# Projection units moved ahead of a turn of normalized rows, and row maxima negated on GpSimd

### Which function is being tuned?

```python
x = x + 0.5 * ffn(layernorm(x), gate, up, down)      # silu(x Wg^T) * (x Wu^T), then Wd^T; M = 1792
# attention, 32 heads of 16:
qkv = layernorm(x) @ qkv_w + qkv_b                   # 512 -> 1536
q, k = rope(q), rope(k)
scores = q @ k.T / sqrt(16) + (1 - causal) * MASK_VAL
probs = softmax(scores)
x = x + (probs @ v) @ out_w + out_b
x = x + 0.5 * ffn(layernorm(x), gate, up, down)
```

### Which lines change?

Five q and k units stand in QKV_PLAN before the first turn of normalized upper rows, where there were three; the other turns follow one unit each, the last behind the first unit of v. The negation and splitting of the row maxima goes from VectorE (a multiplication and a fused multiply-subtract, straight into f16) to GpSimd (a multiplication into a new fp32 buffer, a copy to f16, a subtraction); VectorE keeps the maximum over the two column halves. The turn of the lower maxima of the next group comes three score tiles later. The later projection units begin at bank 3 of their five instead of bank 0, the first scores wait only for the last users of their own banks, and the wait for all of v and its padding goes to the first product with v. The padding (two memsets of v_ext) comes earlier in GpSimd's queue, and the additions of the output bias there come behind the lower negation.

```diff
--- before.py
+++ after.py
@@ -140,6 +140,7 @@
 
 
         max_rows = [at(f"max_rows{half}", (178, 176)[half], [2 * GH, HALF], F16) for half in range(2)]
+        neg_scaled = at("neg_scaled", 179, [P, 2, HT, GH], F32)
         out_bias = at("out_bias", 162, [P, E], F32)
         stack_q = [at(f"stack_q{n}", kib, [P, 2, S], F16) for n, kib in enumerate((0, 16, 28))]
         stack_k = [at(f"stack_k{n}", kib, [P, 2, S], F16) for n, kib in enumerate((8, 116, 36))]
@@ -367,10 +368,10 @@
 
             return "kq"[i % 2], i % 8 // 2, i // 8
 
-        QKV_PLAN = [("qk", 0), ("qk", 1), ("qk", 2)]
-        for i in range(HT):
-            QKV_PLAN += [("norm", HT + i), ("qk", 3 + i)]
-        QKV_PLAN += [("qk", 7)] + [("v", st) for st in range(HT)]
+        QKV_PLAN = [("qk", i) for i in range(5)]
+        for i in range(3):
+            QKV_PLAN += [("norm", HT + i), ("qk", 5 + i)]
+        QKV_PLAN += [("v", 0), ("norm", ST - 1)] + [("v", st) for st in range(1, HT)]
         QKV_LOW = len([item for item in QKV_PLAN if item[0] != "norm"])
         QKV_PLAN += [("qk", 8), ("qk", 9), ("v", 4), ("qk", 10)]
         leading = [("max", 0, n) for n in range(NMAX)]
@@ -395,7 +396,7 @@
                 while k < len(work) and (sum(cost[:k]) * sum(columns) < sum(cost) * sum(columns[:n + 1])):
                     side.append(work[k])
                     k += 1
-                    if k == NMAX_LOW + 3:
+                    if k == NMAX_LOW + 6:
                         side.append(("max_rows", g + 1, 0))
                 if n == (0 if g > 0 else HT - 1):
                     side.insert(1, ("max_rows", g, 1))
@@ -435,7 +436,7 @@
         def qkv_slot(item):
 
             k = [other for other in QKV_PLAN if other[0] in ("qk", "v")].index(item)
-            return k, 2 + k % 6 if k < QKV_LOW else (k - QKV_LOW) % 5
+            return k, 2 + k % 6 if k < QKV_LOW else (k - QKV_LOW + 3) % 5
 
         def wait_apart(eng, signal, count):
 
@@ -789,13 +790,35 @@
                 pool.tensor_tensor(qk_lo[i % 3][:, :], turned[i % 3][:, :], qk_hi[i % 3][:, :], ALU.subtract
                                    ).then_inc(qk_lo_ready, 1)
 
+            def negate_max(g, half):
+
+                k = 2 * g + half
+                if half == 0:
+                    pool.wait_ge(side_taken["dve"], side_count(("max", g, NMAX_LOW - 1)))
+                    top_of_row = maxima[:, 0, 0:HT, :]
+                else:
+                    pool.wait_ge(row_max_step, g + 1)
+                    top_of_row = row_max[:, :, :]
+                if g > 0:
+                    pool.wait_ge(side_taken["act"], side_count(("max_rows", g - 1, half)))
+                pool.tensor_scalar(neg_scaled[:, half, :, :], top_of_row, -1.0 / ROW_UNIT, 0.0, ALU.mult, ALU.add
+                                   ).then_inc(neg_max_ready, 1)
+                pool.wait_ge(neg_max_ready, 3 * k + 1)
+                pool.tensor_copy(neg_max[:, half, :, :, 0], neg_scaled[:, half, :, :]).then_inc(neg_max_ready, 1)
+                pool.wait_ge(neg_max_ready, 3 * k + 2)
+                pool.tensor_tensor(neg_max[:, half, :, :, 1], neg_scaled[:, half, :, :], neg_max[:, half, :, :, 0], ALU.subtract
+                                   ).then_inc(neg_max_ready, 1)
+
             by_cosine(0)
             for i in range(1, QK_UNITS):
                 by_cosine(i)
+                if i == QK_UNITS - 1:
+                    negate_max(0, 0)
                 rope_lo(i - 1)
+                if i == HT:
+                    pool.memset(v_ext[:, :, :, D:D + 1], 1.0).then_inc(v_padded, 1)
+                    pool.memset(v_ext[:, :, :, D + 1:32], 0.0).then_inc(v_padded, 1)
             rope_lo(QK_UNITS - 1)
-            pool.memset(v_ext[:, :, :, D:D + 1], 1.0).then_inc(v_padded, 1)
-            pool.memset(v_ext[:, :, :, D + 1:32], 0.0).then_inc(v_padded, 1)
 
             for kind, g, *rest in ATTEND:
                 if kind == "score" and DIAG[rest[0]]:
@@ -805,8 +828,10 @@
                     wait_apart(pool, exp_done, 2 * NPV * g + 2 * n + pair + 1)
                     pool.affine_select(out=tile, in_=tile, compare_op=ALU.is_ge, fill=0.0, base=0,
                                        pattern=[[0, 2], [1, P]], channel_multiplier=-1).then_inc(diag_masked, 1)
-                if kind == "score" and 1 <= g <= KT and rest == [HT + 1, 1]:
-                    c = g - 1
+                if kind == "max" and (g, rest[0]) != (0, NMAX_LOW - 1) and rest[0] in (NMAX_LOW - 1, NMAX - 1):
+                    negate_max(g, int(rest[0] == NMAX - 1))
+                if kind == "max" and 2 <= g <= KT + 1 and rest[0] == NMAX_LOW - 1:
+                    c = g - 2
                     pool.wait_ge(out_bias_loaded, 16)
                     for st in (2 * c, 2 * c + 1):
                         pool.tensor_tensor(xres[:, st, :], xres[:, st, :], out_bias[:, :], ALU.add).then_inc(bias_added, 1)
@@ -1181,30 +1206,19 @@
                 item = ("max", g, n)
                 st, c, width, heads = MAX_TILES[n]
                 dve.wait_ge(side_ready, SIDE_AT[item] + 1)
+                if n == 0 and g > 0:
+                    dve.wait_ge(neg_max_ready, 6 * g - 5)
+                if n == NMAX_LOW and g > 0:
+                    dve.wait_ge(row_max_step, g)
                 dve.tensor_reduce(maxima[:, c // BANK, st, heads[0]:heads[-1] + 1:2],
                                   ps[:, side_bank(item), 0:len(heads) * width].rearrange("p (j n) -> p j n", n=width),
                                   AX.X, ALU.max).then_inc(side_taken["dve"], 1)
-                if n in (NMAX_LOW - 1, NMAX - 1):
-                    negate_max(g, int(n == NMAX - 1), side_count(item))
-
-            def negate_max(g, half, taken):
-
-                k = 2 * g + half
-                dve.wait_ge(side_taken["dve"], taken)
-                if half == 0:
-                    top_of_row = maxima[:, 0, 0:HT, :]
-                else:
-                    top_of_row = row_max[:, :, :]
+                if n == NMAX - 1:
+                    dve.wait_ge(side_taken["dve"], side_count(item))
+                    if g > 0:
+                        dve.wait_ge(neg_max_ready, 6 * g - 2)
                     dve.tensor_tensor(row_max[:, :, :], maxima[:, 0, HT:ST, :], maxima[:, 1, HT:ST, :], ALU.max
                                       ).then_inc(row_max_step, 1)
-                    dve.wait_ge(row_max_step, g + 1)
-                if g > 0:
-                    dve.wait_ge(side_taken["act"], side_count(("max_rows", g - 1, half)))
-                dve.tensor_scalar(neg_max[:, half, :, :, 0], top_of_row, -1.0 / ROW_UNIT, None, ALU.mult
-                                  ).then_inc(neg_max_ready, 1)
-                dve.wait_ge(neg_max_ready, 2 * k + 1)
-                dve.scalar_tensor_tensor(neg_max[:, half, :, :, 1], top_of_row, -1.0 / ROW_UNIT, neg_max[:, half, :, :, 0],
-                                         ALU.mult, ALU.subtract).then_inc(neg_max_ready, 1)
 
             dve.wait_ge(squares_summed, 1)
             dve.tensor_reduce(norm_squared[:, 0:1], ps[:, 2, 0:KT + 1], AX.X, ALU.add).then_inc(norm_taken, 1)
@@ -1512,7 +1526,7 @@
             def turn_max_rows(g, half):
 
                 item = ("max_rows", g, half)
-                pe.wait_ge(neg_max_ready, 2 * (2 * g + half) + 2)
+                pe.wait_ge(neg_max_ready, 3 * (2 * g + half) + 3)
                 wait_side_bank(item)
                 for t in range(HT):
                     ins = pe.matmul(ps[0:2 * GH, side_bank(item), t * P:(t + 1) * P],
@@ -1550,10 +1564,11 @@
                         pe.wait_ge(max_rows_in[half], 64 * (g + 1))
                     if e >= 2:
                         pe.wait_ge(exp_done, e - 1)
-                    elif pair == 0:
-                        pe.wait_ge(qk_biased, QK_UNITS)
-                        pe.wait_ge(v_taken, ST)
-                        pe.wait_ge(v_padded, 2)
+                    else:
+                        for bank in (2 * pair, 2 * pair + 1):
+                            last, n_last = [other for other in QKV_PLAN if other[0] in ("qk", "v")
+                                            and qkv_slot(other)[1] == bank][-1]
+                            pe.wait_ge(qk_biased if last == "qk" else v_taken, n_last + 1)
                     for j in range(2):
                         rows = slice(j * SLOT, j * SLOT + KB)
                         ins = pe.matmul(ps[:, 2 * pair + j, c:HALF], stack_k[g % 3][rows, pair, kt * P:(kt + 1) * P],
@@ -1565,7 +1580,10 @@
                     half, kt = PV_STEPS[n]
                     c = first_col(half, kt)
                     step = NPV * g + n
-                    if kt == 0 and 2 * g + half > 0:
+                    if step == 0:
+                        pe.wait_ge(v_taken, ST)
+                        pe.wait_ge(v_padded, 2)
+                    elif kt == 0:
                         pe.wait_ge(ctxT_taken, 2 * g + half)
                     if DIAG[n]:
```

### Where does the old version spend its time?

How to read it: one execution, slowest core, us unless ns; L and a number is a source line. 1 busy time by engine, 2 the same in 40 slices (tenths; PEclk the granted TensorE clock), 3 DMA queues, 4 the chain that set the end, 5 groups by cost and what they waited for, 6 DMA issues and landing times.

```text
span 919.1 us, 13284 instructions
## 1 busy us (share of the span) xinstructions
PE 835.3 (91%) x4876; PEld 588.9 (64%) x4876; DVE 548.5 (60%) x901; ACT 447.4 (49%) x587; POOL 330.5 (36%) x344
## 2 busy tenths in 40 slices
PE   0799898999989899988899889997989999999997
PEld 0588787877778687633433343432768888888885
DVE  5877888877346676867988888990461111112232
ACT  6867777776516132325777777878221111111110
POOL 5787888879910354610432342222010000000000
PEclk9899999999999999967999999999899999999999
DMA  7433444335247021303110111000202222234555
GB/s 187 145 114 138 161 160 158 139 144 206 111 176 242 12 80 47 104 13 94 37 33 5 36 36 33 6 1 2 93 0 92 92 92 92 91 98 152 204 188 183
DMA packets 38539, 91.86 MB, mean 100 GB/s; under 512 B 12478, under 2 KB 21438, under 8 KB 31308
## 3 DMA queue, kind: packets, MB, share of 16 engines
q1 hardware_dynamic: 38460, 91.01, 29.1%
q10 hardware_dynamic: 16, 0.01, 0.0%
HBM read 62.29 MB, written 28.45 MB: 99 GB/s over the span
## 4 chain that ended last, share of the span: by engine, by line
PE 60%; DVE 19%; ACT 7%; issue 6%; POOL 5%; DMA 1%; SPq 0%; DVEq 0%; POOLq 0%; ACTq 0%
DVE maxima L1184 8%; PE ps L1350 7%; PE ps L1351 7%; PE ps L1352 7%; PE ps L1574 6%; PE ps L1501 5%; PE ps L1368 4%; PE ps L1370 4%; PE ps L1369 4%; PE ps L1559 2%; ACT lines L850 2%; DVE ps L1055 2%; DVE ps L1051 2%; POOL w_scaled L698 2%; PE ps L1584 1%
## 5 line engine op out<-in xcount | busy, mean ns | idle before, releaser
L1184 DVE TENSOR_REDUCE maxima<-ps 128x1 f32<-128x512 f32 (+3 forms) x320 | 184.3, 630 | 29.8 <-PE ps L1507 19.6
L982 ACT ACTIVATE probs<-ps,qk_unscale 128x1024 f32<-128x1024 f32 (+1 forms) x192 | 164.2, 899 | 72.6 <-PE ps L1559 70.9
L1350 PE MATMUL ps<-xT_hi,wT 128*128 128x512 f32 x448 | 180.6, 403 | 11.7 <-DVE wT L1063 5.8
L1351 PE MATMUL ps<-xT_hi,wT 128*128 128x512 f32 x448 | 177.7, 397 | 0.0
L1352 PE MATMUL ps<-xT_lo,wT 128*128 128x512 f32 x448 | 177.6, 396 | 0.0
L1071 DVE TENSOR_TENSOR hid<-silu_g,ps 128x512 f32<-128x512 f32 (+1 forms) x56 | 38.3, 685 | 137.9 <-PE ps L1352 137.1
L806 POOL TENSOR_SCALAR_AFFINE_SELECT probs<-probs 128x256 f32<-128x256 f32 x128 | 51.5, 407 | 184.6 <-ACT probs L982 184.5
L1501 PE MATMUL ps<-stack_k,stack_q 48*128 48x512 f16 (+3 forms) x384 | 109.0, 350 | 7.1 <-DVE maxima L1184 4.8
L1350 PEld LDWEIGHTS ps<-xT_hi,wT 128*128 128x128 f32 x448 | 86.2, 192 | 32.4 <-DVE wT L1063 8.6
L864 ACT ACTIVATE silu_g<-ps 128x512 f32<-128x512 f32 x56 | 33.2, 592 | 136.2 <-PE ps L1352 136.1
L1352 PEld LDWEIGHTS ps<-xT_lo,wT 128*128 128x128 f32 x448 | 86.1, 192 | 18.7
(11 more groups left out here) (131 smaller groups left out, 1360.0 us busy)
## 6 DMA issues: line engine op xcount, KB each, us to landing
wT<-weights_split SPq DMA_DIRECT2D x35, 1024.0 KB, 4.7
weights_split<-wT SPq DMA_DIRECT2D x21, 1024.0 KB, 3.9
codes<-in_L_ffn_gate_q SPq DMA_DIRECT2D x14, 256.0 KB, 3.3
codes<-in_L_ffn_up_q SPq DMA_DIRECT2D x14, 256.0 KB, 3.8
codes<-in_L_ffn_down_q SPq DMA_DIRECT2D x14, 256.0 KB, 3.1
raw_w<-in_L_attn_qkv_w SPq DMA_DIRECT2D x4, 768.0 KB, 6.2
stack_q<-qk_rows SPq DMA_DIRECT2D x42, 64.0 KB
stack_k<-qk_rows SPq DMA_DIRECT2D x42, 64.0 KB
```

The costliest lines, as they stand in the source:

```text
L982: act.activation(probs[step % 3][pair][:, :, c:HALF], ps[:, 2 * pair:2 * pair + 2, c:HALF], ACT.Exp, scale=qk_unscale[:, 1:2]).then_inc(ex ...
L1184: dve.tensor_reduce(maxima[:, c // BANK, st, heads[0]:heads[-1] + 1:2], ps[:, side_bank(item), 0:len(heads) * width].rearrange("p (j n) -> ...
L1350: pe.matmul(bank, w[0], xT_hi[:, kt, cols], start=kt == 0, stop=False)
L1351: pe.matmul(bank, w[1], xT_hi[:, kt, cols], start=False, stop=False)
```

### How fast was the old version?

| what | us |
|---|---|
| median of 3 runs (lowest, highest) | 920.08 (919.88, 920.57) |
| the profiled execution, its own time | 920.82 |
| its span in the trace | 919.1 |
| busy: TensorE, VectorE, ScalarE, GpSimd | 835.3, 548.5, 447.4, 330.5 |
| first two bias evictions of projection units start at | 309.12, 311.78 |
| attention, 430 to 645: start of the second lower negation (L1206) in three groups with a bias addition | 481.45, 511.87, 542.32 |
| start of the reductions that follow it in two groups without one | 572.91, 600.96 |
| 303 to 650: TensorE's weight loads for score tiles waited for VectorE's maxima | 71.9 (126 times) |

### Did it help?

The edit cost 2.0% of the run time.

The changed kernel takes 938.47 us (median of four runs, 937.82 to 940.96); the kernel before, measured beside it, takes 919.98 us. The ratio is 1.0205, with a 95% interval of 1.0189 to 1.0220. 909 us was forecast, with a range of 901 to 916 us; the change goes the other way, by 18.5 us.

What follows compares the result with a forecast made beforehand. The prediction saw TensorE pausing for VectorE at the start of the projections and VectorE as the engine others wait for in attention. Gains of 5 + 5 + 1 = 11 us gave 909 us, range 901 to 916 us.

Steps and rivals of the forecast that it cites:

- the removal of two negations from VectorE: Attention, lower half: 1.6 us leave VectorE's queue in each of four groups, about 0.4 us in three others.
- The way to the other side: Rotation backlog eats the early gain, GpSimd holds upper turns and masks 1 us longer in seven groups: 924 us; slower: 0.07.
- the 0.5 us a turn: Attention, upper half: GpSimd's three dependent steps make TensorE wait some 0.5 us longer; counted as even against negations leaving VectorE.
- Attention without the block: Attention: of 6.4 + 1.2 us of negations leaving VectorE, 5 us gained, as TensorE idles only 1 to 2 us a group.
- Five units ahead of the turn: Start of projections: two more units fill TensorE's 3.75 us pause; of about 7 us with clock, 5 us gained.
- The earlier padding: Padding of the values, together with looser waits before the first scores: perhaps 1 us gained.

### Why was the prediction wrong?

**The place of the bias block: the step that failed.** The prediction counted the removal of two negations from VectorE and has no term for GpSimd's block of bias additions and weight splits, as if it stood where it did before. The change had also moved this block: it is hung on the last lower row-maximum tile of the next group, and that tile stands between the two scores of the group's fourth step. So 4.4 us of work (2.49 + 0.61 + 1.26) came ahead of the last diagonal mask of the lower half in GpSimd's queue, in four groups. TensorE stood 4.49 us before the product that needs the mask, and was then granted only 1.2 GHz from 495 to 501 us. The four groups grew from 30.1 to 34.5 us on average. This is the main cause of the outcome: with the block alone put back behind the mask, the changed kernel took 914.18 us instead of 938.47 us, and each group 27.83 us. The block's new place costs 24 us, and without it the change is faster than the kernel before (ratio 0.9939, interval 0.9909 to 0.9969).

**The way to the other side.** The prediction's rival had GpSimd hold masks and turns, 1 us in seven groups, because of the negation, and ended at 924 us. The mechanism (a mask behind other work in an ordered queue) was right, the work and the size were not: the negation is 0.8 us with its gaps and holds little, the block is 4.4 us. With the block put back TensorE waited 2.9 us for masks from 430 to 650 us, as in the kernel before, and 3.4 us in seven times for GpSimd's negation, which is about the 0.5 us a turn that the prediction allowed for.

**Attention without the block: right, and too small.** 5 us were forecast for the negations that leave VectorE, on the ground that TensorE has only 1 to 2 us of idle time a group. With the block, the padding and the order of the units put back, negation on GpSimd, the later turn, the banks and the waits were left, and the kernel took 909.93 us beside 919.07 us. 8.8 of the 9.1 us are the four groups with a block, from 120.2 to 111.4 us together. The 1 to 2 us hold for groups without a block; one with a block was idle for 2.7 us in 30 us and had a granted clock of 0.94. Each had a wait of 1.49 us before the turn; behind it the first of the four ran on at full clock and took 28.9 us, and the other three had a stretch at half clock (0.50 from 486 to 488 us) and took 30.4 us each. With the block behind the mask the idle time was 1.6 us in 30 us and the granted clock 1.00. A group without a block gained 0.2 us (28.04 and 27.84 us); 0.4 us were counted for each of three, and the two lower negations there took 0.58 us. How much is due to the later turn, to GpSimd and to the banks and waits was not measured apart.

**Five units ahead of the turn: wrong.** The prediction gave them 5 us, for a pause of 3.75 us and some 3.5 us of lost clock. The pause did go, and the stretch from 303 to 325 us was full at a granted clock of 1.00. But the third normalized tile stands in VectorE's queue behind the rotations of the two added units, so the wait came back at the third turn, 4.83 us long even with the padding put back, and the clock fell there (0.50 from 329 to 333 us). With the old list of three units instead of five, all else equal, the kernel took 909.93 us beside 909.83 us. The runs leave up to some 2 us open either way.

**The earlier padding: wrong in sign.** It was counted, with looser waits, as 1 us gained. Its 3.35 us memset ran beside the third normalization, which took 4.16 us instead of 0.54 us and made the wait 8.44 us. Putting the padding back gave 4.35 us, from 914.18 to 909.83 us.

**The sum as measured:** 919 us, less 9 for what acts in attention, 0 for the five units, plus 4 for the padding, plus 24 for the block's place, makes 938 us. The terms are differences between kernels in which one part after another was put back, so they add up by construction. A part can be worth something else in other company: the block's place alone, in the kernel before, cost 9.7 us.

### What carries over to other kernels?

When a diff hangs a piece of side work on another event of a shared plan, write out that engine's queue around the new place and ask which instruction of the critical path now stands behind it. The price depends on the work's length and on what TensorE waits for there anyway: the same 4.4 us of work cost 6.6 us a group in the changed kernel and 2.45 us in the kernel before. Off-path work belongs behind the last short instruction that others wait for, not at the moment its inputs allow. Filling a pause with units whose follow-up work goes to the engine that ends the pause moves the wait to the next hand-over, so look at the second and third one as well as the first.

### What did the runs show of the hardware?

- A stall of TensorE of 4.49 us was followed here by some 6 us at 1.2 GHz (granted clock 0.50 from 495 to 501 us), so its price was not the wait alone. The four groups took 34.5 us on average, and 27.8 us with the block put back, 6.6 us less. Of these, 4.35 us are the later start of the product that needs the mask (6.11 instead of 1.76 us after the product ahead of it); the rest came behind it, where the clock was low.
- The same wait can come with and without a fall of the clock. In the kernel before, each of the four groups waited 1.49 us before the turn of the lower maxima. The first kept a granted clock of 1.00 from 455 to 459 us and took 28.9 us; the second had 0.50 from 486 to 488 us and took 30.4 us.
- The same block ahead of the same mask cost 2.45 us a group in the kernel before, where the turn of the lower maxima stands ahead of the product and TensorE already waited for it. It cost 6.6 us where that turn had moved behind the product and the group otherwise ran at full clock. That the turn's place makes the difference is read from the traces; no run changed it alone.
- VectorE's normalization of 128 x 512 fp32 numbers went from 0.54 to 4.16 us beside a GpSimd memset of 3.35 us, and was 0.54 us again with the memset put back. The second of its tiny negations (128 x 16) took 0.18 us by itself and 1.2 us beside a GpSimd addition of 1.25 us. Four reductions out of PSUM took 2.47 us beside such additions and 2.48 us ahead of them.
